# Reciprocal roots of all normalisations by one power on POOL in place of ten steps on DVE

## What was changed

The steps k = 5 to 14 go from DVE. Step 2 adds n*eps already, step 4 makes the variance itself (divided by n), and POOL takes it to the power -0.5, one 128x4 instruction against a constant tile. The steps 15 and later wait for POOL's semaphore. POOL's program gets the 40 powers at fixed places between its other work, and its copies of keys for the third layer move from the end of its weight cuts to a place between them, so their wait for the first stage's end moves with them.

```diff
@@ -74,7 +73,9 @@
 K_ID, K_TRI, K_HEAD, K_QUAD, K_IOTA = 0, 128, 256, 272, 276
 K_COLS = K_IOTA + 12
 STAGES = 8
-LN_COUNT = 16
+ROOT_STEPS = 1
+ROOTED = 5 + ROOT_STEPS
+LN_COUNT = ROOTED + 1
 
 
 K3 = 3
@@ -92,8 +93,8 @@
 LATE_ROW = EARLY * SEQ
 AHEAD = (EARLY * TILES + 2) * K3
 H_RING, Y_RING = 4, 6
-LN3 = 15
-CONSTS = 14
+LN3 = ROOTED
+CONSTS = 15
 EARLY_CUTS = 6 * BATCHES
 assert EARLY_CUTS * PIECE == W_UP and PIECES == EARLY_CUTS + BATCHES * E1
 SEND_STEPS, PLACE_STEPS, TABLE_STEPS = 12, 4, 16
@@ -190,6 +191,7 @@
         norm_x, norm_h = ({"stats": sb(f"stats_{i}", [P, TILES, 6]), "mean": sb(f"mean_{i}", [P, TILES]),
                            "var": sb(f"var_{i}", [P, TILES]), "rstd": sb(f"rstd_{i}", [P, TILES]),
                            "tmp": sb(f"tmp_{i}", [P, TILES])} for i in "xh")
+        minus_half = sb("minus_half", [P, TILES])
         gate = sb("gate", [P, TILES, 12])
         logit3 = sb("logit3", [P, TILES, 12])
         gexp = sb("gexp", [P, TILES, 12])
@@ -411,6 +413,7 @@
         def _(pool):
             nc.gpsimd.memset(ones[:, :], 1.0).then_inc(pre["const"], 1)
             nc.gpsimd.memset(ones16[:, :], 1.0).then_inc(pre["const"], 1)
+            nc.gpsimd.memset(minus_half[:, :], -0.5).then_inc(pre["const"], 1)
             nc.gpsimd.memset(onesb[:, :], 1.0).then_inc(pre["const"], 1)
             pool.wait_ge(ld["const"], 16)
             nc.gpsimd.tensor_copy(tri16[:, :], kc[:, K_TRI:K_TRI + P]).then_inc(pre["const"], 1)
@@ -429,14 +432,38 @@
                            allow_small_or_imprecise_dtypes=True).then_inc(pre["const"], 1)
             pool.wait_ge(pre["const"], CONSTS)
 
+            def root(ln, base, small):
+
+                var, rstd, tmp = (small[i][:, :] for i in ("var", "rstd", "tmp"))
+                pool.wait_ge(ln, base + 5)
+                nc.gpsimd.tensor_tensor(rstd, var, minus_half[:, :], ALU.pow).then_inc(ln, 1)
+
+            def roots(stage, b):
+
+                s, r0 = SET[stage]
+                root(s["ln"], LN_COUNT * (b + r0), norm_x)
+
+            def root_again(b):
+                root(M["ln2"], LN_COUNT * b, norm_x)
+
+            def root_hidden(b):
+                root(M["dve"], ROOTED * b, norm_h)
+
+            def root_sent(q):
+                root(D["ln"], (LN3 + 1) * q, norm_h)
+
             def keys_apart(l):
                 pool.wait_ge(pre["kT"], l + 1)
+                if l == 2:
+                    pool.wait_ge(A[0]["x"], BATCHES)
                 for b in range(BATCHES):
                     ins = nc.gpsimd.tensor_tensor(kbd[l][:, b, :, :], bcast(kT[:, l, b, :], 1, HEADS),
                                                   bcast(headm, 2, KEYS), ALU.mult)
                 ins.then_inc(pre["kbd"], 1)
 
+            roots("a0", 0)
             keys_apart(0)
+            roots("a0", 1)
             keys_apart(3)
 
             def cut_low(n):
@@ -449,10 +476,21 @@
             pool.wait_ge(pre["const"], CONSTS + 1)
             nc.gpsimd.memset(fill.bitcast(I32).rearrange("p (o w) -> p o w", o=2)[:, :, W_ID:W_ID + 1], NOWHERE)\
                 .then_inc(pre["const"], 1)
-            for n in range(EARLY_CUTS):
-                cut_low(n)
-            pool.wait_ge(A[0]["x"], BATCHES)
-            keys_apart(2)
+            for b in range(BATCHES):
+                cut_low(4 * b)
+                cut_low(4 * b + 1)
+                roots(*(("a0", b + 2) if b < 2 else ("f0", b - 2)))
+                cut_low(4 * b + 2)
+                cut_low(4 * b + 3)
+            for b in range(BATCHES):
+                roots(*(("f0", b + 2) if b < 2 else ("a1", b - 2)))
+                cut_low(4 * BATCHES + 2 * b)
+                cut_low(4 * BATCHES + 2 * b + 1)
+                if b == 0:
+                    keys_apart(2)
+            roots("a1", 2)
+            roots("a1", 3)
+            roots("f1", 0)
 
             s = F[1]
             for b in range(BATCHES):
@@ -462,10 +500,18 @@
                         pool.wait_ge(s["hh"], 2 * (S1 * b + e) + c + 1)
                         nc.gpsimd.tensor_tensor(hl[:, j, at + c, :], big[:, j, at + c, :], hh[:, j, at + c, :],
                                                 ALU.subtract).then_inc(s["split"], 1)
+                    if e == 1:
+                        roots(*following("f1", b, b < BATCHES - 1))
+                    if e == E1 - 1 and b == BATCHES - 1:
+                        roots("a2", 1)
                     if e:
                         cut_low(EARLY_CUTS + E1 * b + e - 1)
 
 
+            roots("a2", 2)
+            roots("a2", 3)
+            roots("f2", 0)
+            root_again(0)
             pool.wait_ge(A[2]["x"], BATCHES + ROUND0[2])
             pool.wait_ge(ld["pair"], 32)
             nc.gpsimd.tensor_tensor(bd_row, bd_row, scale64[0:1, :].to_broadcast([1, E3 * P]), ALU.mult)
@@ -473,6 +519,15 @@
             nc.gpsimd.tensor_copy(bd2[0:1, :], bd_row)
             pool.drain()
             nc.gpsimd.tensor_tensor(bd_low, bd_row, bd2[0:1, :], ALU.subtract).then_inc(pre["const"], 1)
+
+            for b in range(BATCHES):
+                if b + 1 < BATCHES:
+                    roots("f2", b + 1)
+                    root_again(b + 1)
+                else:
+                    roots("a3", 0)
+                root_hidden(b)
+            roots("a3", 1)
 
             pool.wait_ge(ld["fill"], 16 * (E3 + 1))
             pool.wait_ge(M["x"], BATCHES)
@@ -491,8 +546,14 @@
                     bounds_check=E3 * ROWS - 1, oob_is_err=False).then_inc(D[f"scat{q // EARLY}"], 16)
 
             steps = [(q, k, t) for q in range(BATCHES) for k in range(K3) for t in range(TILES)]
+            roots("a3", 2)
+            root_sent(0)
+            roots("a3", 3)
+            root_sent(1)
             for q, k, t in steps[:AHEAD]:
                 send(q, k, t)
+                if q < EARLY and (k, t) == (0, 2):
+                    root_sent(q + 2)
 
             def give(i, u):
 
@@ -1008,7 +1069,7 @@
                 scores(0, 1)
                 if l == 0:
                     pe.wait_ge(pre["vbd"], 1)
-                    pe.wait_ge(pre["const"], 6)
+                    pe.wait_ge(pre["const"], CONSTS)
                 turn(0, 0)
                 if l == 3:
                     for b in range(BATCHES):
@@ -1361,29 +1422,22 @@
 
                 stats, mean, var, rstd, tmp4 = (small[i] for i in ("stats", "mean", "var", "rstd", "tmp"))
                 me, se, mo, so = (stats[:, :, i] for i in (1, 2, 4, 5))
+                if 5 <= k < 15:
+                    return
                 if k > 1:
-                    dve.wait_ge(ln, base + k)
-                root = float(np.sqrt(n)) if k in (12, 14) else 1.0
+                    dve.wait_ge(ln, base + min(k, ROOTED))
                 if k < 2:
                     nc.vector.bn_stats(stats[:, 2 * k, :], src(2 * k))
                     ins = nc.vector.bn_stats(stats[:, 2 * k + 1, :], src(2 * k + 1))
                 elif k == 2:
                     tt(tmp4[:, :], me, mo, ALU.subtract)
-                    tt(var[:, :], se, so, ALU.add)
+                    stt(var[:, :], se, n * EPS, so, ALU.add, ALU.add)
                     ins = tt(mean[:, :], me, mo, ALU.add)
                 elif k == 3:
                     ts_(mean[:, :], mean[:, :], 0.5, None, ALU.mult)
-                    ins = stt(tmp4[:, :], tmp4[:, :], n / 4.0, tmp4[:, :], ALU.mult, ALU.mult)
+                    ins = stt(tmp4[:, :], tmp4[:, :], 0.25, tmp4[:, :], ALU.mult, ALU.mult)
                 elif k == 4:
-                    ins = stt(var[:, :], tmp4[:, :], n * EPS, var[:, :], ALU.add, ALU.add)
-                elif k == 5:
-                    ins = ts_(rstd[:, :].bitcast(I32), var[:, :].bitcast(I32), -0.5, MAGIC, ALU.mult, ALU.add)
-                elif k in (6, 9, 12):
-                    ins = stt(tmp4[:, :], rstd[:, :], -0.5 * root, rstd[:, :], ALU.mult, ALU.mult)
-                elif k in (7, 10, 13):
-                    ins = tt(tmp4[:, :], tmp4[:, :], var[:, :], ALU.mult)
-                elif k in (8, 11, 14):
-                    ins = stt(rstd[:, :], tmp4[:, :], 1.5 * root, rstd[:, :], ALU.add, ALU.mult)
+                    ins = stt(var[:, :], var[:, :], 1.0 / n, tmp4[:, :], ALU.mult, ALU.add)
                 else:
                     for t in (2 * k - 30, 2 * k - 29):
                         ins = ts_(dst(t), src(t), mean[:, t:t + 1], rstd[:, t:t + 1], ALU.subtract, ALU.mult)
@@ -1531,7 +1585,7 @@
                         dve.wait_ge(A[3]["x"], ROUND0[3] + q + 1)
                     if k == 2 and q:
                         dve.wait_ge(D["normed"], 3 * q - 2)
-                    if k < LN3:
+                    if k < 15:
                         ln_step(k, (LN3 + 1) * q, D["ln"], lambda t: X[:, TILES * q + t, :], None, None, P, norm_h)
                     else:
                         dve.wait_ge(D["ln"], (LN3 + 1) * q + LN3)
@@ -2017,7 +2071,7 @@
                         if aside:
                             aside(u)
 
```

(7 more changed lines are left out.)

## What the kernel has to compute

```python
def _layernorm(x, axis=-1, eps=1e-05):
    m = jnp.mean(x, axis=axis, keepdims=True)
    v = jnp.var(x, axis=axis, keepdims=True)
    return (x - m) / jnp.sqrt(v + eps)
...
x = x + _L0_xattn_ref(_layernorm(x, axis=-1), ctx_1024, ...)   # 16 heads
x = x + _L0_ffn_ref(_layernorm(x, axis=-1), ...)               # 8 experts, gated silu, top 2, capacity
x = x + _L1_xattn_ref(_layernorm(x, axis=-1), ctx_1024, ...)   # one head, masked
x = x + _L1_ffn_ref(_layernorm(x, axis=-1), ...)               # 1 shared + 8 routed experts, top 2
x = x + _L2_xattn_ref(_layernorm(x, axis=-1), ctx_1024, ...)   # 16 heads
x = x + _L2_ffn_ref(_layernorm(x, axis=-1), ...)               # layer_norm, w1, gelu, layer_norm(512), w2
x = x + _L3_xattn_ref(_layernorm(x, axis=-1), ctx_1024, ...)   # 16 heads
x = x + _L3_ffn_ref(x, ...)    # its argument is _layernorm(x); 12 experts, top 3, gelu
```

## Baseline

| what | value |
|---|---|
| median of 3 runs | 839.42 us (838.12 to 843.57) |
| profiled execution | 839.9 us, span 838.1 us |
| TensorE granted clock, mean | 0.893 of full speed |
| PE busy | 658.4 us (79%), 4721 instructions |
| DVE busy | 664.5 us (79%), 2280 instructions |
| ACT busy | 404.9 us (48%), 932 instructions |
| POOL busy | 277.1 us (33%), 294 instructions |
| chain of waits, by engine | DVE 40%, PE 36%, issue 12%, ACT 8%, DMA 2%, DVE queue 1%, POOL 1% |

### Its profile

One profiled execution on the slowest core, in us unless ns is written; L12 is line 12 of the kernel. 1 busy time (PEld: TensorE's weight loads), 2 busy tenths in 40 slices (PEclk: granted clock), 3 DMA queues, 4 the chain that ended last, 5 costly groups with the idle time before them and its releaser, 6 DMA issues.

```text
span 838.1 us, 17041 instructions
## 1 busy us (share of the span) xinstructions
PE 658.4 (79%) x4721; PEld 429.5 (51%) x4721; DVE 664.5 (79%) x2280; ACT 404.9 (48%) x932; POOL 277.1 (33%) x294
## 2 busy tenths in 40 slices
PE   4589876768988787888699848899852899999981
PEld 3366533335454454545366415566641667766760
DVE  6899699987879879799877889877867577666773
ACT  1366533313665565855344416554421556565651
POOL 2223100120555555555200300000165377444441
PEclk9799699975999999999799969998955799999996
DMA  5032100000011111111992000000012122232214
GB/s 150 10 85 67 47 20 19 10 10 1 19 40 28 28 38 29 37 29 35 285 280 54 0 1 1 0 1 1 8 48 70 37 71 73 62 108 64 52 31 126
DMA packets 44376, 43.50 MB, mean 52 GB/s; under 512 B 7133, under 2 KB 42085, under 8 KB 44310
## 3 DMA queue, kind: packets, MB, share of 16 engines
q1 hardware_dynamic: 40470, 36.34, 16.3%
q0 software_dynamic: 3808, 6.36, 2.3%
q10 hardware_dynamic: 32, 0.00, 0.0%
HBM read 22.43 MB, written 21.74 MB: 53 GB/s over the span
## 4 chain that ended last, share of the span: by engine, by line
DVE 40%; PE 36%; issue 12%; ACT 8%; DMA 2%; DVEq 1%; POOL 1%; SPq 0%; ACTq 0%; POOLq 0%
PE pb L837 4%; PE pb L906 3%; PE pb L836 3%; DVE o L1716 3%; DVE xn L1389 3%; DVE big L1930 3%; PE pb L1216 3%; DVE o L1891 2%; PE pb L925 2%; PE pb L838 2%; PE pb L916 2%; PE pb L1219 2%; PE pb L1273 2%; DVE tmp_x L1384 2%; PE pb L939 2%
## 5 line engine op out<-in xcount | busy, mean ns | idle before, releaser
L463 POOL TENSOR_TENSOR hl<-big,hh 128x512 f16<-128x512 f32 x72 | 83.4, 1179 | 125.2 <-ACT hh L707 125.2
L836 PE MATMUL pb<-W,hh 128*128 128x128 f16 (+2 forms) x352 | 80.8, 261 | 44.2 <-POOL hl L463 28.9
L741 ACT ACTIVATE big<-pb,col 128x128 f32<-128x128 f32 x284 | 80.9, 368 | 62.7 <-PE pb L838 49.4
L500 POOL DMA_INDIRECT made<-hl,big x71 | 72.0, 1015 | 83.6 <-DVE hl L1999 76.2
L445 POOL TENSOR_TENSOR W<-stage,W 128x384 f16<-128x384 f32 x56 | 52.2, 934 | 118.6 <-ACT stage L519 118.6
L837 PE MATMUL pb<-W,hl 128*128 128x128 f16 (+2 forms) x352 | 80.3, 259 | 0.0
L838 PE MATMUL pb<-W,hh 128*128 128x128 f16 (+2 forms) x352 | 79.9, 259 | 0.0
L707 ACT ACTIVATE hh<-big 128x512 f16<-128x512 f32 x72 | 44.2, 630 | 61.2 <-DVE big L1930 61.2
L836 PEld LDWEIGHTS pb<-W,hh 128*128 128x128 f16 x352 | 35.8, 102 | 69.8 <-POOL hl L463 22.5
L1992 DVE CAST hh<-big 128x512 f16<-128x512 f32 x71 | 31.9, 450 | 49.2 <-ACT big L741 48.9
L836 PE MATMUL pb<-hh,W 128*128 128x128 f16 x284 | 62.4, 230 | 4.6 <-DVE hh L1984 4.0
(11 more groups left out here) (294 smaller groups left out, 1806.4 us busy)
## 6 DMA issues: line engine op xcount, KB each, us to landing
sent<-row SPq DMA_DIRECT2D x12, 1040.0 KB, 15.9
stage<-moe_w SPq DMA_DIRECT2D x56, 192.0 KB, 2.4
big<-sent SPq DMA_DIRECT2D x71, 65.0 KB, 1.9
kbd<-made SPq DMA_DIRECT2D x4, 768.0 KB, 5.6
made<-hl,big POOLq DMA_INDIRECT x71
out<-X SPq DMA_DIRECT2D x4, 256.0 KB, 4.5
X<-x SPq DMA_DIRECT2D x1, 768.0 KB, 9.1
aw<-attw SPq DMA_DIRECT2D x1, 704.0 KB, 7.4
```

Of the source, the lines that this page charges most:

```text
L463: nc.gpsimd.tensor_tensor(hl[:, j, at + c, :], big[:, j, at + c, :], hh[:, j, at + c, :], ALU.subtract).then_inc(s["split"], 1)
L500: nc.gpsimd.indirect_dma_start(made, bass.IndirectOffsetOnAxis(blk_id[u], 0), y3[u % Y_RING], None, bounds_check=ROWS * K3 - 1, oob_is_err ...
L741: A_(h3[u % H_RING][:, c, :], pb[u % 4][:, c * P:(c + 1) * P], ACT.Gelu, scale=1.0 / WSCALE, bias=col[:, bass.ds(C_BUP + c + 4 * e, 1)]).t ...
L836: mm(dst, sh, mh, start=start, stop=False)
```

## Forecast, written ahead of the run

No single bound: the chain of waits gives DVE 40%, PE 36%. Of about 90 us DVE work removed, 54 us lies on the path; about 34 us is kept after waits, powers and hand-over: 805 us, range 785 to 828.

## Measured

The edit saved 3.1% of the run time.

| what | before | changed |
|---|---|---|
| median | 841.50 us of 4 runs (838.12 to 844.31) | 814.55 us of 4 runs (814.18 to 818.61) |
| ratio of the runs | | 0.9687, 95% interval 0.964 to 0.9734 |
| profiled execution | 839.9 us, span 838.1 | 818.6 us, span 816.8 |
| TensorE granted clock, mean | 0.893 | 0.890 |

The account below looks back on a forecast made before the run.

Parts of the forecast that it names:

- About 90 us of DVE work goes: Ten dependent 128x4 instructions leave each of 40 normalisations: 77.2 us busy on the x buffers, 13 us for the other 80.
- The fourth stage gains most: Between 310 and 410 us, lines 1384, 1382 and 1380 alone have 10.2% of the chain, so this stage gains most.
- Sixty per cent of the removed busy time lies on the path: Line 1384 has 17 us of chain for 27.6 us busy, or 60%; of the 90 us removed that is 54 us.
- other engines and the power take back 20: Waits for PE or ACT in the fifth, sixth and last stages, plus power and hand-over, leave about 34 of 54 us.
- named this stage as one that would give time back: In the fifth, sixth and last stages PE or ACT is close behind, so much freed time becomes waiting for them.
- The power costs about 0.5 us: Each of the 40 powers on POOL was guessed at about 0.5 us, from a 128x4 iota's 0.13 us.
- power and hand-over cost some 8 us: Exposed in the first normalisation, at the ends of the stages and in the last sent batch; together some 8 us.
- A slow power would turn the sign: Strongest way to the other side: a power of say 4 us gives about 850 us; chance of slower 0.07.
- The way named: POOL runs in order, so each of the fourth stage's four to eight roots delays the subtractions PE waits for.

## Review

### Why the prediction was right, and which steps missed

The forecast was 805 us (785 to 828) with a clear gain; 814.55 us was measured, against 841.50 us before. **The main cause of the gain is the removal of the 400 small root steps (4 columns each, ten to a normalisation) from DVE.** With the powers left on POOL, the ten steps put back in the fourth stage alone gave 826.4 us, and put back in the 27 other normalisations on the x buffers 828.2 us: 11.8 and 13.7 us of the 27. Part of each figure goes with TensorE's granted clock, which was 0.899 in three of the changed kernel's four executions. By the one at 0.890 the whole change is worth about 22 us, and the two parts are about 8 and 9 us. The other 5 us are not shown to be the steps': no run put back the 80 steps on the other buffers, nor POOL's old order. With the power taken off POOL and one bit-trick step on DVE in its place (the refinement left out) the kernel took 810.9 us, 3.7 us from the changed one and with overlapping intervals. So nine of the ten steps carry most of the gain, and a power in place of the tenth changes little.

- *About 90 us of DVE work goes.* The groups removed add up to that, but DVE's busy time fell by 76.7 us. Two reasons show in the traces. Small instructions overlap in the engine, so sums of groups overstate it: of the 90 us only 70.6 us are covered by no other DVE instruction. And some of what had waited behind POOL is now another instruction. In the first normalisation the ten steps went. But the power came 1.5 us after its input was ready, behind POOL's constants, and DVE waited 2.54 us for it. The four 128x128 normalisations that follow then fell beside POOL's key products. The changed kernel there:

```profile
8.29 1.04 POOL L439 TENSOR_TENSOR rstd_x<-var_x,minus_half 128x4 f32<-128x4 f32 x1
9.32 4.04 POOL L460 TENSOR_TENSOR kbd<-kT,kc 128x512 f32<-128x512 f32 x4
9.37 4.09 DVE L1443 TENSOR_SCALAR xn<-X,mean_x,rstd_x 128x128 f32<-128x128 f32 x4 [2.54 <-POOL rstd_x L439]
...
13.60 1.09 PE L928 MATMUL pb<-kc,xn 128*128 128x128 f32 x4 [5.27 <-DVE xn L1443]
```

  They took 4.09 us where they had taken 1.24, and TensorE's transposes start 8.45 us after the first statistics, against 8.42 us before: nothing was gained.
- *The fourth stage gains most, since small steps stand behind POOL there.* Right: its steps cost 0.54 us each against 0.16 us undisturbed, and it gave 11.9 of the 21.3 us between the two traces. Fifty steps put back there made the stage 8.5 us longer, though nothing waits for their results. How a step comes to stand behind POOL was seen directly in the sixth stage, when POOL's 2.7 us instruction was moved: one and the same DVE instruction went from 2.02 to 0.17 us. The Trainium skill, page "SBUF — State Buffer", section "SBUF: two separate sides", describes an exclusive lock on a port pair that DVE and GpSimd share, taken by DVE instructions with two SBUF inputs (against a GpSimd instruction that reads SBUF) or in a two-port mode, and held for the whole instruction. The trace agrees: the 128x4 instruction with two inputs lasted 2.02 us beside a POOL instruction of 2.74 us, while a one-input bn_stats beside another of 3.08 us kept its usual 0.69 us.
- *Sixty per cent of the removed busy time lies on the path, 54 us, and other engines and the power take back 20.* The 54 us was right, with some luck: it was scaled up from one line's share, rounded on the page to 2% where the trace gives 1.6%, yet all removed steps together hold 52 us of the chain. What was mis-sized is how much of it comes back: the prediction kept 34 us, and 27 us came by the medians, 21.3 us between the two traces. A share of the chain says what stood on the path, not what its removal brings. In the fourth stage the steps held 24.4 us of the chain and 11.9 us came back. In the sixth they held 6.4 us and nothing came back, although 20.1 us of DVE's time went. Its last three batches took 40.4 us in both kernels with TensorE at full clock in both, so DVE did not set their pace. DVE's waits for TensorE before its adds in the stage grew from 6.3 to 14.5 us, and for the gelu from 1.8 to 12.9 us. Its first batch took 37.2 us in place of 36.6, and there TensorE was at 1.2 GHz for 26.6 us (456.7 to 483.3 us of the changed kernel's trace, granted 0.50), against 13.7 us before (485.2 to 498.9 us). That this ate what the first batch would have gained is likely and not shown. The prediction had named this stage as one that would give time back.
- *The power costs about 0.5 us, and power and hand-over cost some 8 us.* The power takes 1.01 us, twice the guess, yet the sum was not far off: the powers hold 8.7 us of the changed kernel's chain, and one DVE step in their place returned 3.7 us by the medians. DVE waited for only 13 of the 40. The other way in which they cost had no term in the sum: in the fourth stage DVE waits for none, and yet the powers hold 4.0 us of the chain, since POOL's subtractions stand behind them. This slack is thin: with every power made twice the kernel took 829.5 us, 15 us more, or 12 at equal clock.
- *A slow power would turn the sign.* It did not at 1 us; at 2 us more than half of the gain was gone. The way named was the right one: with each power made twice, TensorE's waits for POOL's subtractions in the fourth stage grew from 25.5 to 30.2 us, and the stage by 4.5 us.

What stays open: how the 13.7 us outside the fourth stage divide. With the steps put back there, the second stage grew by 7.3 us in the profiled execution, more than the 2.6 us that it had gained by the change, at a granted clock of 0.88 against 0.91 (0.93 before). Why the changed kernel was granted 0.899 in three executions and 0.890 in one is open too. Whether full clock at the start of the sixth stage would have let it gain was not tried.

### What to carry to other kernels

A chain of tiny DVE instructions costs most where POOL works beside it: look at their mean in each stage, not over the kernel, and move or shorten those first. Even a power six times as long as one step is nearly free on an engine that idles, as long as few of its users wait for it and little stands behind it in that engine's queue; count both before and after. Compare executions at the same granted clock: here the changed kernel took 4 us less at 0.899 than at 0.890, about as much as it gained when every power was taken away. Do not price a removal by its share of the chain: ask in each stage which other chain, here product, gelu and statistics, arrives at the same join.

### What the runs showed of the hardware

- A 128x4 float32 power on POOL takes 1.01 us (40 instances, 0.996 to 1.053), about as long as its float32 128x512 multiplication (1.09 us in this kernel); a 128x4 iota takes 0.13 us. Two powers in a row started 0.98 us apart. The Trainium skill, page "Perfetto Trace Analysis", section "GPSIMD Engine Instruction", advises to time such instructions from start to start; here the two measures agree.
- A POOL instruction on a single partition (1x1536) held up 128-partition DVE instructions just as a wide one does: 2.97 us in place of 0.54.
- Moving that POOL instruction moved the harm: the 128x4 subtraction it used to meet went from 2.02 to 0.17 us, the 128x512 normalisation it now met from 0.54 to 2.97 us, and the stage stayed at 77.6 us.
